# Six places for the raw weights of the first stage, and its small jobs moved between steps

## The edit

The raw tiles of the ffn get a buffer of their own, `wfs`, with six places in place of three of `wxs`. The store of each slice is issued four raw tiles later in the queue's order than before, the first fetch of a slice and the save of `xnq` are placed two and four tiles later in the order, and the scan's first weights are fetched without waiting for the last raw tiles. The three masks of steps 24 to 26 are made in steps 10 to 12. The step sizes are made in steps 1 to 9 and not 1 to 7, and the running sums and all that hangs on them (`CUM`, `PERM`) come two steps later.

```diff
@@ -43,8 +43,8 @@
 NBT = P // BLK
 SLOTS = P // RANK
 STEPS = 2 * FT
-CUM = 8
-PERM = 16
+CUM = 10
+PERM = 18
 OUTW = 12
 TABS = 3
 CREDIT = 8
@@ -59,6 +59,7 @@
 PIECES = 4
 AHEAD = 3
 RING = 3
+RAW = 6
 
 
 ORDER = [("x", 2), ("x", 3), ("z", 0), ("x", 4),
@@ -195,6 +196,7 @@
         tot = sb(ctx, "tot", [P, NT, NH])
         csT = sb(ctx, "csT", [P, NT, P])
         csE = sb(ctx, "csE", [P, NT, P])
+        wfs = sb(ctx, "wfs", [P, RAW, KT, P])
         wfp = sb(ctx, "wfp", [P, RING, 2, KT, P], F32R)
         tabs = sb(ctx, "tabs", [P, HALVES, G, TABS, CH, HG])
         csb = sb(ctx, "csb", [P, PARTS, L], BF16)
@@ -203,7 +205,7 @@
         s_wc, s_wdt, s_c2 = sem("p_wc"), sem("p_wdt"), sem("p_c2")
         s_cp, s_ct, s_cc = sem("p_cp"), sem("p_ct"), sem("p_cc")
         s_tp, s_tt, s_tc = sem("p_tp"), sem("p_tt"), sem("p_tc")
-        d_f = [sem(f"p_f{b}") for b in range(AHEAD)]
+        d_f = [sem(f"p_f{b}") for b in range(RAW)]
         s_const = sem("p_const")
         s_pool = sem("p_pool")
         s_bn = sem("p_bn")
@@ -282,11 +284,11 @@
             sp.dma_start(c2f[:], c2).then_inc(s_c2, 16)
             sp.dma_start(wdts[:, :, 0:NH], wdt).then_inc(s_wc, 16)
             sp.dma_start(wdts[:, :, NH:], c1).then_inc(s_wc, 16)
-            sp.dma_start(wxs[:, 0], source(0)).then_inc(d_f[0], 16)
+            sp.dma_start(wfs[:, 0], source(0)).then_inc(d_f[0], 16)
             for t in range(CH, NT):
                 sp.dma_start(residual(t), hidden[t * P:(t + 1) * P, :]).then_inc(s_hid[t], 16)
             for i in range(1, AHEAD):
-                sp.dma_start(wxs[:, i], source(i)).then_inc(d_f[i], 16)
+                sp.dma_start(wfs[:, i], source(i)).then_inc(d_f[i], 16)
             sp.dma_start(dtb[:], bc(dt_bias, 0, [P, NH])).then_inc(s_wdt, 16)
             sp.dma_start(aneg[:], bc(a_log, 0, [P, NH])).then_inc(s_wdt, 16)
             sp.dma_start(cws[:].rearrange("p g t k -> p g (t k)"), cw).then_inc(d_const, 16)
@@ -296,14 +298,15 @@
                 sp.dma_start(dch[e * HD:(e + 1) * HD], d_skip[e].unsqueeze(0).broadcast_to([HD, G, XT])
                              ).then_inc(d_const, 16)
             for i in range(AHEAD, 2 * STEPS):
-                sp.wait_ge(s_lo, i - AHEAD + 1)
-                sp.dma_start(wxs[:, i % AHEAD], source(i)).then_inc(d_f[i % AHEAD], 16)
-                if i == 18:
+                if i >= RAW:
+                    sp.wait_ge(s_lo, i - RAW + 1)
+                sp.dma_start(wfs[:, i % RAW], source(i)).then_inc(d_f[i % RAW], 16)
+                if i == 22:
                     sp.wait_ge(s_split, 2 * KT)
                     sp.dma_start(xn_dram, xnq[:].bitcast(F32)).then_inc(d_saved, 16)
-                if i == 2 * OUTW:
+                if i == 2 * OUTW + 2:
                     sp.dma_start(stage[:], wout[0][:, 0]).then_inc(d_raw, 16)
-                n = i // 2 - OUTW - 2
+                n = i // 2 - OUTW - 4
                 if 0 <= n < XT and i % 2 == 0:
                     sp.wait_ge(st_lo, n + 1)
                     sp.dma_start(whi_dram[0][:, n], stagh[:].bitcast(F32)).then_inc(d_st, 16)
@@ -312,8 +315,6 @@
                     sp.wait_ge(d_st, 32 * (n + 1))
                     sp.dma_start(stage[:], wout[0][:, n + 1]).then_inc(d_raw, 16)
             for k in range(AHEAD):
-                last = max(i for i in range(2 * STEPS) if i % AHEAD == k)
-                sp.wait_ge(s_lo, last + 1)
                 sp.dma_start(wxs[:, k], wp[0, k]).then_inc(d_w[k], 16)
             sp.wait_ge(w_lo, CREDIT + 1)
             sp.dma_start(wxs[:, 0], wp[0, AHEAD]).then_inc(d_w[0], 16)
@@ -323,7 +324,7 @@
         def gpsimd(pool):
             def low(i):
                 pool.wait_ge(s_hi, i + 1)
-                pool.tensor_tensor(wfp[:, i % RING, 1], wxs[:, i % AHEAD], wfp[:, i % RING, 0],
+                pool.tensor_tensor(wfp[:, i % RING, 1], wfs[:, i % RAW], wfp[:, i % RING, 0],
                                    ALU.subtract).then_inc(s_lo, 1)
 
             def low_tile(k):
@@ -391,8 +392,8 @@
                     pool.wait_ge(s_stage, 2)
                     pool.memset(segl[PAIRS:], 1.0).then_inc(s_mask, 1)
                     pool.wait_ge(s_mask, 5)
-                if 24 <= n < 24 + PARTS:
-                    m = n - 24
+                if 10 <= n < 10 + PARTS:
+                    m = n - 10
                     pool.wait_ge(s_mask, 5 + m)
                     pool.affine_select(out=segr[:], in_=segr[:], compare_op=ALU.not_equal, fill=-1.0,
                                        base=-PAIRS - m * HG, pattern=[[-1, HG], [0, P]],
@@ -435,7 +436,7 @@
 
         def scalar(act):
             def high(i):
-                act.wait_ge(d_f[i % AHEAD], 16 * (i // AHEAD + 1))
+                act.wait_ge(d_f[i % RAW], 16 * (i // RAW + 1))
                 j = i - RING
                 if j == 0:
                     act.wait_ge(s_in, 1)
@@ -443,7 +444,7 @@
                     act.wait_ge(s_in, (j + 1) // 2 + 1)
                 elif j > 0:
                     act.wait_ge(s_o, j // 2)
-                act.activation(wfp[:, i % RING, 0], wxs[:, i % AHEAD], ACT.Copy).then_inc(s_hi, 1)
+                act.activation(wfp[:, i % RING, 0], wfs[:, i % RAW], ACT.Copy).then_inc(s_hi, 1)
 
             def high_tile(k):
                 act.wait_ge(d_w[k], 16)
@@ -606,28 +607,27 @@
                     dve.tensor_scalar(tot[:], av[:], 1.0, None, ALU.add).then_inc(s_v, 1)
                     dve.wait_ge(s_v, 3)
                     dve.tensor_scalar(cs[:], tot[:], 1.0, None, ALU.subtract).then_inc(s_sp, 1)
+                if n == 2:
                     dve.wait_ge(s_sp, 2)
                     dve.tensor_scalar(dt[:], cs[:], 0.0, None, ALU.is_equal).then_inc(s_v, 1)
-                if n == 2:
                     dve.wait_ge(s_v, 4)
                     dve.tensor_tensor(cs[:], cs[:], dt[:], ALU.add).then_inc(s_v, 1)
-                if 2 <= n < 6:
+                if 3 <= n < 7:
                     dve.wait_ge(s_v, 5)
-                    two = slice(2 * n - 4, 2 * n - 2)
+                    two = slice(2 * n - 6, 2 * n - 4)
                     dve.reciprocal(cs[:, two], cs[:, two]).then_inc(s_v, 1)
-                if n == 4:
+                if n == 7:
                     dve.wait_ge(s_dact, 3)
                     dve.tensor_tensor(tot[:], tot[:], dt[:], ALU.add).then_inc(s_v, 1)
-                if n == 5:
-                    dve.wait_ge(s_v, 9)
+                    dve.wait_ge(s_v, 10)
                     dve.tensor_tensor(tot[:], tot[:], av[:], ALU.mult).then_inc(s_v, 1)
-                if n == 6:
+                if n == 8:
                     dve.wait_ge(s_v, 11)
                     dve.tensor_tensor(tot[:], tot[:], cs[:], ALU.mult).then_inc(s_v, 1)
                     dve.wait_ge(s_v, 12)
                     dve.scalar_tensor_tensor(out=dt[:], in0=v[:], scalar=0.0, in1=tot[:], op0=ALU.max,
                                              op1=ALU.add).then_inc(s_v, 1)
-                if n == 7:
+                if n == 9:
                     dve.wait_ge(s_v, 13)
                     dve.wait_ge(s_dact, 1)
                     dve.scalar_tensor_tensor(out=v[:], in0=dt[:], scalar=-1.0, in1=bc(aneg[:], 1, [P, NT, NH]),
```

## What the kernel has to compute

```python
xn = layernorm(x)                              # 1024 tokens x 512
out = x + mamba(xn) + ffn(xn)

# ffn: one of 32 hidden units of each block is picked for each token
inter = xn @ c1_w.T @ c2_w.T                   # 1792 units, rank 16
idx   = argmax(inter in blocks of 32)
h     = relu(<w1[idx], xn>)
ffn   = sum(h * w2t[idx])                      # w1, w2t: 1792 x 512

# mamba, the first of its parts
dt    = softplus(xn @ w_dt.T + dt_bias)        # 1024 x 128 heads: the step sizes
Adt   = -exp(A_log) * dt
A_cumsum = cumsum(Adt, within a chunk)         # the running sums
# ... then the in projection, the convolution, the scan over chunks, the gate,
# a norm over groups, and y @ out_proj_w.T
```

## The kernel as it stood

| | us |
|---|---|
| median of 3 runs | 1937.63 (1935.46 to 1938.17) |
| the profiled execution, its span | 1934.4, 1932.7 |
| TensorE busy in the span | 1860.7 (96%) |
| VectorE, ScalarE, GpSimd busy | 1456.6, 1169.6, 957.4 |

### One profiled run, no edit

How to read it: one execution, slowest core, us unless ns; L and a number is a source line. 1 busy time by engine, 2 the same in 40 slices (tenths; PEclk the granted TensorE clock), 3 DMA queues, 4 the chain that set the end, 5 groups by cost and what they waited for, 6 DMA issues and landing times.

```text
span 1932.7 us, 29123 instructions
## 1 busy us (share of the span) xinstructions
PE 1860.7 (96%) x10310; PEld 1464.1 (76%) x10310; DVE 1456.6 (75%) x1713; ACT 1169.6 (61%) x1910; POOL 957.4 (50%) x704
## 2 busy tenths in 40 slices
PE   6997989999999999999999999999999999999987
PEld 5675767777777777777777777878787878787865
DVE  7985646868787877778786878686878787877767
ACT  4334446677677776767676556566665656565643
POOL 5765843555455454555454444444443444444333
PEclk9998999999999999999999999999999999999999
DMA  3334453455454646463646253333424242424231
GB/s 104 120 92 131 156 187 94 140 177 171 159 184 132 210 132 222 132 216 128 207 127 235 86 187 99 118 108 102 137 78 157 83 162 83 157 71 157 67 126 44
DMA packets 123981, 264.60 MB, mean 137 GB/s; under 512 B 18496, under 2 KB 25408, under 8 KB 123584
## 3 DMA queue, kind: packets, MB, share of 16 engines
q1 hardware_dynamic: 89120, 161.55, 26.1%
q10 hardware_dynamic: 34720, 101.20, 16.3%
HBM read 216.82 MB, written 45.88 MB: 136 GB/s over the span
## 4 chain that ended last, share of the span: by engine, by line
PE 80%; DVE 5%; DMA 4%; POOL 4%; ACT 2%; issue 2%; ACTq 1%; SPq 1%; DVEq 0%; POOLq 0%
PE bank L1145 39%; PE bank L1244 6%; PE bank L1265 6%; PE bank L1203 6%; PE bank L1258 5%; PE bank L1178 5%; PE bank L1165 5%; PE bank L1210 3%; PE bank L1190 3%; DMA wlo_scratch<-stage 2%; DMA wxs<-w 1%; POOL wfp L326 1%; PE bank L791 1%; PE bank L762 1%; PE bank L1234 1%
## 5 line engine op out<-in xcount | busy, mean ns | idle before, releaser
L1145 PE MATMUL bank<-xnp,wxp 128*128 128x512 f32 x3432 | 861.8, 403 | 8.9 <-POOL wxp L1524 3.5
L1145 PEld LDWEIGHTS bank<-xnp,wxp 128*128 128x128 f32 x3432 | 634.9, 189 | 160.2 <-POOL wxp L1524 11.3
L1524 POOL TENSOR_TENSOR wxp<-wxs,wxp 128x512 fp32r<-128x512 f32 x286 | 381.6, 1336 | 532.6 <-ACT wxp L1374 532.0
L1624 DVE SCALAR_TENSOR_TENSOR conv<-bank,cws,conv 128x509 f32<-128x509 f32 (+2 forms) x480 | 358.0, 746 | 11.3
L1381 ACT ACTIVATE conv<-bank,cbs,cws 128x512 f32<-128x512 f32 x160 | 124.2, 776 | 289.6 <-PE bank L1145 256.3
L1555 POOL TENSOR_TENSOR yl<-gT,yh 128x1024 fp32r<-128x1024 f32 x63 | 154.2, 2448 | 217.2 <-ACT yh L1439 217.2
L1727 DVE SCALAR_TENSOR_TENSOR M<-M,gb 128x1024 f32<-128x1024 f32 x128 | 176.0, 1375 | 7.5 <-DVE gb L1719 0.5
L1374 ACT ACTIVATE wxp<-wxs 128x512 fp32r<-128x512 f32 x286 | 178.2, 623 | 0.7 <-DMA wxs<-wp 0.7
L1425 ACT ACTIVATE ya<-xT,dch 128x128 f32<-128x128 f32 x512 | 156.2, 391 | 0.0
L1416 ACT ACTIVATE M<-bank 128x1024 f32<-128x1024 f32 x64 | 65.6, 1025 | 134.8 <-PE bank L1210 134.7
L1258 PE MATMUL bank<-wosh,yh 128*128 128x512 f32 x512 | 135.9, 407 | 5.7 <-issue 5.0
(11 more groups left out here) (179 smaller groups left out, 2838.5 us busy)
## 6 DMA issues: line engine op xcount, KB each, us to landing
wxs<-wp SPq DMA_DIRECT2D x288, 256.0 KB, 2.8
wosh<-whi_scratch ACTq DMA_DIRECT2D x64, 512.0 KB, 6.0
wosl<-wlo_scratch ACTq DMA_DIRECT2D x64, 512.0 KB, 11.1
ecs<-ecs_scratch ACTq DMA_DIRECT2D x112, 256.0 KB, 4.3
stage<-wout SPq DMA_DIRECT2D x64, 256.0 KB, 3.0
whi_scratch<-stagh SPq DMA_DIRECT2D x64, 256.0 KB, 2.0
wlo_scratch<-stage SPq DMA_DIRECT2D x64, 256.0 KB, 2.3
wxs<-w SPq DMA_DIRECT2D x56, 256.0 KB, 2.8
```

Of the source, the lines that this page charges most:

```text
L1145: last = pe.matmul(bank(k), wxp[:, k % 2, a, kk, :], xnp[:, b, kk, :], start=kk == 0 and a + b == 0, stop=kk == KT - 1 and a == 1)
L1524: pool.tensor_tensor(wxp[:, k % 2, 1], wxs[:, k % AHEAD], wxp[:, k % 2, 0], ALU.subtract).then_inc(w_lo, 1)
L1624: last = dve.scalar_tensor_tensor(out=conv[:, n % CB, back:], in0=bank(k)[:, 0:TH - back], scalar=cws[:, g, j, i:i + 1], in1=conv[:, n % C ...
```

## A guess before measuring

The prediction took the slice loop without TensorE, steps 12 to 19, as the bound where the change acts. 7 + 4 + 2.5 - 1.5 - 2.5 = 9.5 us gave 1928 us, 8 in 10 between 1921.5 and 1933.5.

## On the chip

About level: a run takes 0.36% less time than it did.

The changed kernel takes 1928.65 us (median of 8 runs, 1925.06 to 1936.77), the kernel before in the same comparison 1936.89 us (median of 8, 1932.01 to 1941.09). The ratio is 0.9964, with a 95% interval from 0.9949 to 0.9980: 7.0 us faster (0.0036 x 1936.89), between 3.9 and 9.9; the medians differ by 8.2 us.

The account below looks back on a forecast made before the run.

Parts of the forecast that it names:

- The length of a round: Slice loop, steps 12 to 19: rounds fall from 9.97 us to about 8.9 us, seven rounds giving 7 us.
- What takes the raw weights out of the loop: Slice loop: six places take the raw weights out of it, but not the slice, as `stage` is still one buffer.
- The masks at the end: Prologue's end: without the 2.00 us mask, and with the first tiles fetched earlier, about 4 us gained.
- The mask ahead of the first slice: Step 12: the moved mask stands ahead of the first slice, 2 us at most; 1.5 us lost in the sum.
- VectorE's spreading: Spreading VectorE's step sizes removes waits such as the 1.74 us in step 8: about 2.5 us gained.
- The exponentials in step 19: ScalarE's 3.4 us of exponentials leave step 17, covered by the loop, for step 19, little covered: about 2.5 us lost.
- The other side of the forecast: Raw weights share DMA engines with slices, rounds stay 10 us: near 1943 us; chance of slower by over 0.2%: 0.05.

## Afterwards

### Why the prediction was right in its time, and where its steps missed

The main cause of the measured gain of 7.0 us (interval 3.9 to 9.9) is the slice loop of steps 12 to 19: its rounds fell from 10.01 to 8.95 us, seven of them 7.4 us. A slice is one of the eight parts of the output weights, and a round is the time from one slice's subtraction on GpSimd to the next. With the slices' transfers put back to their old place in the sync queue's order, and nothing else, the rounds were 10.24 us and the kernel took 1936.80 us, 8.2 us more than the changed kernel by the medians and 6.6 us by the ratios to the kernel before (0.9998 against 0.9964). All five kernels with six places and the later order have rounds of 8.80 to 9.14 us.

**The length of a round: right.** The forecast took the one buffer of the slice as the limit that stays (subtract 1.3, store 2.9, fetch 3.2, scale and round 1.4, "about 8.9 us"; these terms add up to 8.8) and not TensorE's step of 6.5 us. Measured 8.95 on average; the round from 141.01 to 149.59 us is made of 1.3, 2.9, 2.9 and 1.5 us in this order, and in longer rounds the store or the fetch takes about 0.5 us more.

**What takes the raw weights out of the loop: only half named.** The prediction gave it to the six places. They do not shorten the rounds alone: with six places and the old order the rounds were 10.24 us. The later order alone is worse: with three places in place of six, and the later order kept, the rounds were 12.82 us and the kernel took 1957.59 us. The queue goes through its list in order, so a transfer's place decides behind which semaphore it waits. In the old order both raw tiles of the next step were listed behind a slice's store, whatever places stood free; in the new order the store stands four tiles later, behind them, and the places let the queue get there without waiting. The Trainium skill, "DMA: Bandwidth & Descriptors", section "Anatomy of one DMA — SWDGE (gpsimd) path", says that the DMA engines do not wait on semaphores and that any such wait happens on the issuing sequencer before dispatch; the trace agrees: with three places, a slice ready at 143.75 us was stored only at 146.61, behind a raw tile issued at 146.24.

**The masks at the end: right.** Forecast about 4 us for making the scan's three masks before the slices and not in the last steps, together with the earlier fetch of the scan's first tiles; the stretch from the end of the outward product of step 20 to the scan's first tiles fell from 49.02 to 45.17 us, 3.9 us. With the masks put back the kernel took 1934.33 us against 1928.65, and that stretch 51.10 us, more than before: GpSimd's work on the running sums, two steps later now, fell into the same steps. What the earlier fetch is worth was not measured apart.

**The mask ahead of the first slice: too small.** The last of the moved masks stands on GpSimd before the first slice. Forecast 1.5 us, "2 us at most"; with the masks back at the end, the first slice came 2.4 us earlier. The mask had taken 2.00 us at the end, and takes 2.46 us in its new place.

**VectorE's spreading: the size is not refuted, its reason is.** Forecast 2.5 us for making the step sizes over nine steps and not seven, because waits of TensorE such as the 1.74 us in step 8 would go. They moved to steps 9 and 10 (1.78 and 1.75 us). From the outward product of step 3 to that of step 12 the changed kernel's trace is 1.25 us shorter than that of before (60.03 against 61.28 us), but traces of four other kernels with the step sizes over nine steps took 58.48 to 59.98 us there; against the one trace of before the gain is thus 1.25 to 2.8 us. With the sizes alone made over seven steps again, a third such wait came (1.72, 1.77 and 1.77 us), that stretch took 62.75 us, and the first slice came 2.7 us later. The times did not resolve it: 1930.58 against 1928.65 us, with nearly the same interval of the ratio.

**The exponentials in step 19: mis-sized by half.** They load a table and hold ScalarE for 3.4 us, and moved from inside the slice loop to just behind it; the forecast priced this at 2.5 us. From the last slice's subtraction to the end of the outward product of step 20 the time rose by 4.9 us, from 6.23 to 11.16. About half of it is the delay that was forecast: the product starts 5.70 us behind the last slice in place of 3.26, 2.4 us later, since ScalarE's whole block stood before the rounding of the hidden units that the product needs. The other half was not in the forecast: behind a wait of 3.03 us the product took 5.46 us where it took 2.97 before, at a granted clock of 0.50 and not 1.00. With the exponentials given one each to steps 20 to 23, the stretch took 5.86 us. With the step sizes, the sums and the exponentials where they were, it took 6.03 us and the whole kernel 1925.78 us, so that this part of the change, as a whole, costs 2.9 us by the medians and 4.6 us by the ratios, whose intervals overlap a little.

The sum of the prediction was 9.5 us; the measured terms are 7.4 + 3.9 + 1.25 - 1.9 (from the outward product of step 12 to the first slice: 5.08 after, 3.16 before) - 4.9, about 5.7 us in the traces, and 7.0 us in the times (8.2 by the medians). The two largest terms were right, and what the others missed is small beside the range. That 1928 us met 1928.65 within one microsecond is partly luck: the forecast gain was 2.5 us more than the ratio gives, and the kernel before came out 0.7 us faster in the comparison than the 1937.63 us that the forecast started from.

The other side of the forecast, rounds that stay at 10 us as raw tiles and slices share the DMA engines, did not come: the rounds are 8.95 us although two raw tiles are still fetched in each, issued as close behind the slice's store and its fetch as before (0.85 and 0.37 us, in the changed kernel at 143.15 and 145.61 us).

### What to carry to other kernels

In a queue that works in order, more buffers help only if the transfers that use them are listed ahead of the waits they should pass; and a later listing helps only if the buffers are there. Compute the loop that is left when one resource is taken out of it, before hoping for the pace of the busiest engine. When a job is moved, ask what covered it where it was: inside a loop that waited for DMA the exponentials cost nothing to speak of (before, the round that held them took 9.97 us, and the average is 10.01 us), and just behind it 4.9 us.

### What the runs showed of the hardware that was not expected

A wait of TensorE could cost more than its own length: behind a wait of 3.03 us in the changed kernel, and of 3.29 and 3.05 us in the kernel with the masks made in the last steps again, the same twelve matrix products took 5.46, 4.36 and 4.45 us at granted clocks of 0.50, 0.66 and 0.65, where 2.97 to 3.01 us at 1.00 are usual. The value of 0.50 is the lower of the clock's two levels, 1.2 GHz, and 1.00 the upper, 2.4 GHz. Not every wait did this: in the kernel with the step sizes made over seven steps again, waits of 2.27, 2.71 and 2.61 us were followed by products of 2.98, 2.97 and 3.01 us at 1.00.

The scatter of the changed kernel's times goes with the clock: 1925.06 us at a mean of 0.995, 1936.77 us at 0.988. In the kernel before the tie is loose: two of its runs, both at 0.992, took 1931.40 and 1938.38 us.

ScalarE's table load takes 1.28 us in every trace. The Trainium skill, "ScalarE: Activation LUTs", section "What ACT_TABLE_LOAD costs", gives 1283 ns for it, and the trace agrees.

In the changed kernel one VectorE product of two bf16 operands took from 0.42 to 1.56 us, by what GpSimd did at the time. Timelines of VectorE and GpSimd after:

```profile
66.92 1.31 DVE L579 TENSOR_TENSOR sel<-sel,rampb 128x512 bf16<-128x512 bf16 x1
...
157.90 0.42 DVE L579 TENSOR_TENSOR sel<-sel,rampb 128x512 bf16<-128x512 bf16 x1
```

```profile
66.65 2.71 POOL L327 TENSOR_TENSOR wfp<-wfs,wfp 128x512 fp32r<-128x512 f32 x2
...
158.49 1.26 POOL L416 TENSOR_TENSOR stage<-stage,stagh 128x512 fp32r<-128x512 f32 x1 [3.23 <-ACT stagh L526]
```

At 157.90 us GpSimd was waiting for the slice; at 66.92 us its subtractions were running. The Trainium skill, "SBUF — State Buffer", section "SBUF: two separate sides", says that VectorE and GpSimd share one port pair, an exclusive lock that an instruction holds as a whole, on VectorE's side also one with two inputs in SBUF, as this product has, against a GpSimd instruction that reads SBUF; these rows agree with it.
